# Graph attention on one core: input statistics moved up into the branch sum on VectorE, and an earlier load of x

## The chip, the cores and the metric

The kernel runs on one core of a Trainium2 chip. The metric is the device time of one execution in microseconds (us), lower is better. All times below are of this core.

## What is computed

For each of 8 graphs of 1024 nodes with 128 features: a layer norm and relu of x, a graph attention layer with 8 heads of 16 features over the adjacency, a second layer norm with gain and shift, an elu, and the residual. Cut to its core:

```python
h = jnp.maximum(_layernorm(x, axis=-1), 0.0)
Wh = (h @ W).reshape(B, N, H, HEAD_DIM)
s1 = jnp.einsum('bnhd,d->bnh', Wh, a1)
s2 = jnp.einsum('bnhd,d->bnh', Wh, a2)
e = s1[:, :, None, :] + s2[:, None, :, :] + edge_emb[adj]
e = jnp.where(e > 0, e, 0.2 * e)
e = jnp.where((adj == 0)[..., None], -1e9, e)
alpha = softmax(e, axis=2)
g = jnp.einsum('bijh,bjhd->bihd', alpha, Wh).reshape(B, N, F)
g = (g - mean(g)) * rsqrt(var(g) + 1e-5) * gamma + beta
out = x + elu(g)
```

## The kernel before

The leaky relu splits each softmax sum into two branches, e > 0 and e <= 0. For each head a 0/1 matrix `g` says where e is positive. It is made in 8 tiles of 128x1024 per head, and the tiles are shared between ScalarE (line 638, 5 or 6 tiles) and GpSimd (line 396, 2 or 3 tiles). VectorE ands it with the adjacency mask (`mask_g`, line 766), TensorE multiplies it by the values (`head`, line 539, into `acc`), and VectorE adds up three bf16 parts (`sum_parts`, line 770, into `sumg`). TensorE also makes one product per graph with the whole mask (`mterm`, line 560), kept by VectorE as `summ`. `combine` and `add_up` join the branches of the graph behind: a product `num = sumg * rho` (line 894), a subtraction `summ = summ - sumg` (line 895) and an addition `num = num + summ` (line 903), each 128x1088. The subtraction doesn't read the product; the addition reads both. `normalise` divides (lines 910 and 912), and `out_stats` takes the mean and variance for the second layer norm (lines 919 to 932).

The order of the work on each engine is written out by hand. Every engine has a function `batch(b, p, front, post, ahead)` for graph b, which goes over the 8 heads h. Three graphs are in work at a time: in graph b's turn the engines do the heads of b, the tail of graph b - 1 (`post`), the scores and values of graph b + 1 (`front`) and the input layer norm of graph b + 2 (`ahead`). Turns 1 to 5 have all three. Turns 1 to 4 are a hardware loop of two iterations of two turns. The matrix `g` has 4 buffers, so a head's tiles can start once TensorE is done with the head 4 before it.

Five steps matter below.

- VectorE at h = 0: `mask_g` of head 1, `sum_parts` of head 7 of the graph behind, then `combine` and `add_up` of graph b - 1.
- VectorE at h = 2: `mask_g` of head 3, then `keep_scores(b + 1)` (lines 829 to 835), which copies the scores of the next graph from PSUM, and then `ln_in(b + 2)`: eight bn_stats (line 795), eight bn_aggr (line 802), one addition of epsilon (line 804).
- TensorE's `score_rows` (line 513) waits for `keep_scores`. ScalarE's `rows_out` (line 649, `sT`) waits for line 513 and stands in ScalarE's queue between tiles of `g` for head 5. ScalarE's `exps` (lines 660, 662) wait for VectorE's line 857 and stand between tiles for head 7.
- GpSimd at h = 2 waits for `out_stats` (`var`, line 932) and computes inverse roots of the graph behind (lines 380 to 384). At h = 3 it makes the tiles of head 5, waits for `ln_in` (`var`, line 804), computes the inverse roots of graph b + 2 and scales its rows (`scale_rows`, line 411, signal `xr_done`). Then come the tiles of head 6.
- SyncE issues all loads but that of the adjacency. In a turn it stores the score rows, reloads them in four broadcasts of 1 MB (`s1bc`, line 312, each waits until two heads of the old scores are used up), and then loads x for graph b + 3 into `x_ln` (line 320, waits for `xr_done`).

Of the kernel before, what the change touches and what calls it, by code (L numbers as in the profile page):

```python
# [15 lines left out]
def gat_block(nc, x, adj, W, a1, a2, edge_emb, gamma, beta, out):  # L16
# [80 lines left out]
    with ctx:  # L97
# [192 lines left out]
        def _(sp):  # L290
# [6 lines left out]

            def scores_out(n, p):

                sp.wait_ge(sT_done, n + 1)  # L300
                sp.dma_start(s1_rows[p, :, :].rearrange("h (t n) -> (h t) n", n=P), sT[:, :]).then_inc(s1_st, 16)
                sp.wait_ge(s1_st, (n + 1) * 16)
                for q in range(H // 2):
                    if not is_zero(n):

                        sp.wait_ge(gen_act, count(act_tiles, n - 1, 2 * q + 1))
                        settle(sp)
                        sp.wait_ge(gen_dve, count(dve_tiles, n - 1, 2 * q + 1))
                        settle(sp)
                        sp.wait_ge(gen_pool, count(pool_tiles, n - 1, 2 * q + 1))  # L310
                        settle(sp)
# [27 lines left out]
            def batch(b, p, front, post, ahead=True):  # L339
                if front:  # L340
                    scores_out(b + 1, 1 - p)
                if ahead:
                    load_x_ln(b + 3)
                if post:
# [396 lines left out]
        def _(dve):  # L741
# [46 lines left out]

            def ln_in(n, source=x_ln, half=0):
                if half:  # L790
# [3 lines left out]
                for t in range(T):  # L794
                    v.bn_stats(stats[:, t, :], source[:, t, :]).then_inc(ln_stats, 1)
                dve.wait_ge(ln_stats, (n + 1) * T)
                settle(dve)
# [5 lines left out]
                dve.wait_ge(ln_mv, (n + 1) * T)  # L803
                v.tensor_scalar(var[:, half, :], mv[:, half, :, 1], EPS, None, ALU.add).then_inc(ln_var, 1)

            def unit_in_rest():
# [77 lines left out]

            def combine(n, p, h0=0, h1=H):

# [6 lines left out]
                r = rho[p][:, :, h0:h1].rearrange("p t (h a) -> p t h a", a=1).broadcast_to([P, T, h1 - h0, V])  # L893
                v.tensor_tensor(nm, sg[:, :, :, 0:V], r, ALU.mult).then_inc(p_rho, 1)
                v.tensor_tensor(sm, sm, sg[:, :, :, V:C], ALU.subtract).then_inc(p_sub, 1)

# [106 lines left out]
            def batch(b, p, front, post, ahead):  # L1003
                for h in range(H):
# [18 lines left out]
                    if h == 0 and post:  # L1023
                        combine(b - 1, 1 - p)
                        add_up(b - 1, 1 - p)
# [3 lines left out]
                    if h == 2:  # L1029
                        if front:  # L1030
                            keep_scores(b + 1, 1 - p)
                        if ahead:
                            ln_in(b + 2)
# [48 lines left out]
```

## Time and profile before

| what | us |
|---|---|
| median of 3 runs | 501.29 |
| lowest and highest | 501.2, 501.7 |
| the profiled execution, its own time | 504.45 |
| span of its records | 502.5 |
| VectorE busy | 448.4 |
| ScalarE busy | 430.6 |
| TensorE busy | 419.1 |
| GpSimd busy | 408.0 |

The profiled execution is 3.16 us longer than the median, and 1.95 us of its time lie outside the span. Busy times overlap. The line of an instruction is that of the code above. A busy time of GpSimd holds time in which an instruction stood still, as the rows further down show. In a row of the timeline the words in square brackets are the idle time of the engine before the instruction and what ended it.

### The profile page before, as it was taken

The numbers are of one execution on the slowest core, as the hardware profiler recorded it, in microseconds if no ns is written. First come the engines' busy times: TensorE is split into PE (matmuls) and PEld (weight loads), VectorE is DVE, ScalarE is ACT, GpSimd is POOL, SyncE is SP. The second block draws the span as 40 slices with busy tenths as digits, with TensorE's granted clock in tenths as the row PEclk, the third lists the DMA queues.
The fourth block names the chain that finished last, engine by engine and source line by source line (L and its number), as shares of the span: only waits on it lengthen the run. The fifth ranks groups of instructions, "written<-read, shape, count | busy, mean of one in ns | idle before, by whom it ended". The sixth has DMA issues, their size and how long they took to land.

```text
span 502.5 us, 15984 instructions
## 1 busy us (share of the span) xinstructions
PE 419.1 (83%) x6730; PEld 410.6 (82%) x6730; DVE 448.4 (89%) x701; ACT 430.6 (86%) x497; POOL 408.0 (81%) x234
## 2 busy tenths in 40 slices
PE   7938989989979889788988999889979999598730
PEld 7828979988979789788987989879979999598730
DVE  4286889889899999999999999999899979997895
ACT  2399699899879998999989998999979998999402
POOL 3169999999999599978999599989999896869601
PEclk9778989979999999999999799989988899799965
DMA  7490767508802774137802773137702062110021
GB/s 136 52 376 7 83 254 148 106 6 95 344 25 85 73 255 141 52 56 95 326 28 85 75 261 132 44 57 103 308 1 85 3 254 87 47 41 1 1 85 42
DMA packets 14900, 56.02 MB, mean 111 GB/s; under 512 B 1648, under 2 KB 2544, under 8 KB 10736
## 3 DMA queue, kind: packets, MB, share of 16 engines
q1 hardware_dynamic: 12656, 46.62, 24.7%
q0 software_dynamic: 2176, 8.39, 17.1%
q8 instruction: 55, 0.90, 0.7%
q14 instruction: 13, 0.11, 0.1%
HBM read 75.71 MB, written 4.46 MB: 160 GB/s over the span
## 4 chain that ended last, share of the span: by engine, by line
DVE 35%; PE 18%; issue 18%; ACT 17%; POOL 10%; DVEq 1%; ACTq 0%; POOLq 0%
ACT g L638 16%; DVE g L766 10%; PE acc L539 7%; POOL g L396 6%; DVE sumg L770 6%; PE mps L560 4%; DVE xp L875 3%; POOL rs L380 2%; PE acc L448 2%; DVE stats L919 2%; DVE fps L942 2%; PE fps L526 2%; DVE agg L912 2%; DVE xp L867 1%; POOL xn L411 1%
## 5 line engine op out<-in xcount | busy, mean ns | idle before, releaser
L638 ACT ACTIVATE g<-s1bc,bigs 128x1024 fp8e4<-128x1024 f32 x346 | 364.7, 1143 | 0.0
L396 POOL TENSOR_SCALAR g<-s1bc,bigs 128x1024 uint8<-128x1024 f32 x158 | 330.7, 2093 | 32.8 <-DMA s1bc<-s_rows 13.4
L539 PE MATMUL acc<-xp,g 128*128 128x102 bf16 x4096 | 212.8, 214 | 26.9 <-DVE g L766 15.7
L539 PEld LDWEIGHTS acc<-xp,g 128*128 128x128 fp8e4 x4096 | 206.9, 99 | 29.4 <-issue 28.3
L766 DVE TENSOR_TENSOR g<-g,mask 128x2048 uint32<-128x2048 uint32 x64 | 150.8, 2357 | 23.0 <-POOL g L396 18.6
L560 PE MATMUL mps<-xp,mask 128*128 128x136 bf16 x1536 | 118.6, 237 | 1.9 <-ACT mask L654 1.9
L560 PEld LDWEIGHTS mps<-xp,mask 128*128 128x128 fp8e4 x1536 | 113.4, 99 | 2.2 <-issue 2.2
L380 POOL TENSOR_TENSOR rs<-var,minus_half 128x8 f32<-128x8 f32 x16 | 40.0, 2502 | 46.2 <-DVE var L932 35.1
L770 DVE TENSOR_REDUCE sumg<-acc 128x272 f32<-128x816 f32 x64 | 63.8, 997 | 0.2
L484 PE MATMUL fps<-ident,xn 128*128 128x128 f32 x96 | 21.8, 313 | 10.9 <-DVE x_res L949 10.9
L484 PEld LDWEIGHTS fps<-ident,xn 128*128 128x128 f32 x96 | 17.2, 224 | 11.5 <-issue 11.5
L465 PEld LDWEIGHTS mps<-pack,adj 128*128 128x128 fp8e4 x512 | 14.4, 97 | 12.7 <-issue 12.7
L465 PE MATMUL mps<-pack,adj 128*128 128x32 bf16 x512 | 15.4, 177 | 11.1 <-ACT mask L654 7.0
L682 ACT ACTIVATE fps<-agg,shift,rs 128x128 f32<-128x128 f32 x56 | 22.0, 451 | 1.0 <-POOL shift L384 1.0
L875 DVE TENSOR_TENSOR xp<-xp 128x2176 f32<-128x2176 f32 x8 | 22.9, 2860 | 0.0
L687 ACT ACTIVATE e_out<-fps 128x1024 f32<-128x1024 f32 x7 | 7.2, 1025 | 16.7 <-DVE fps L944 16.7
L485 PE MATMUL fps<-ident,shift 128*128 128x128 f32 x96 | 21.2, 307 | 0.0
L867 DVE TENSOR_TENSOR xp<-fps,xp 128x1024 f32<-128x1024 f32 x16 | 18.7, 1213 | 2.6 <-PE fps L526 2.6
L785 DVE SCALAR_TENSOR_TENSOR summ<-wsum,lone,mps 128x136 f32<-128x136 f32 x64 | 19.9, 352 | 1.3
L526 PE MATMUL fps<-w_sb,hT 128*128 128x128 f32 x128 | 16.1, 279 | 5.6 <-DVE expo L852 5.6
L878 DVE TENSOR_TENSOR xp<-xp 128x2176 f32<-128x2176 f32 x8 | 20.3, 2537 | 0.0
L526 PEld LDWEIGHTS fps<-w_sb,hT 128*128 128x128 f32 x128 | 14.9, 192 | 6.2 <-issue 6.2
(80 smaller groups left out, 363.3 us busy)
## 6 DMA issues: line engine op xcount, KB each, us to landing
s1bc<-s_rows SPq DMA_DIRECT2D x32, 1024.0 KB, 6.4
adj<-in_adj_dram POOLq DMA_DIRECT2D x8, 1024.0 KB, 13.8
x_res<-in_x_dram SPq DMA_DIRECT2D x9, 512.0 KB, 3.7
x_ln<-in_x_dram SPq DMA_DIRECT2D x7, 512.0 KB, 6.6
out_dram<-x_res SPq DMA_DIRECT2D x7, 512.0 KB, 2.8
out_dram<-x_res SPq DMA_DIRECT2D x2, 256.0 KB, 2.0
s_rows<-sT SPq DMA_DIRECT2D x8, 32.0 KB, 4.9
w_sb<-in_L_gnn_W_dram SPq DMA_DIRECT2D x1, 64.0 KB, 3.5
```

Of the source, the lines that this page charges most:

```text
L380: pool.tensor_tensor(rs[:, half, :], var[:, half, :], minus_half[:, :], ALU.pow).then_inc(roots, 1)
L396: pool.tensor_scalar(gu8[:, h % NG, j, :], s1bc[:, h, :], BIG, bigs2[p][:, j, h:h + 1], ALU.mult, ALU.add).then_inc(gen_pool, 1)
L465: last = nc.tensor.matmul(mps_flat[:, w:w + P // R], adj_j[:, t, k, :, r], pack[:, :], start=True, stop=True)
L484: nc.tensor.matmul(fps[:, t * P:(t + 1) * P], xn[:, t, :], ident[:, :], start=True, stop=False)
L526: last = nc.tensor.matmul(fps[:, t * F:(t + 1) * F], hT[:, t * P:(t + 1) * P], w_sb[:, :], start=True, stop=True)
L539: last = nc.tensor.matmul(acc[h % 2][:, t, 0:CP].rearrange("p (a c) -> p a c", a=PARTS), g8[:, h % NG, j, t * P:(t + 1) * P], xp16[p][:, j ...
L560: last = nc.tensor.matmul(mterm_bank(q)[:, c, :].rearrange("p (h c) -> p h c", h=H), mask8[p][:, j, t * P:(t + 1) * P], xp16[p][:, j, :, a ...
L638: nc.scalar.activation(g8[:, h % NG, j, :], s1, ACT.Relu, bias=bigs2[p][:, j, h:h + 1], scale=BIG, saturate=False).then_inc(gen_act, 1)
L766: v.tensor_tensor(g[:, h % NG, :, :], g[:, h % NG, :, :], mask[p][:, :, :], ALU.bitwise_and).then_inc(g_done, 1)
L770: v.tensor_reduce(sumg[p][:, :, h, :], acc[h % 2][:, :, 0:CP].rearrange("p t (a c) -> p t c a", a=PARTS), axis=AX.X, op=ALU.add).then_inc( ...
L867: v.tensor_tensor(q[:, :, c * V:c * V + DH], wh, f.broadcast_to([P, T * H, DH]), ALU.mult).then_inc(values_done, 1)
L875: v.tensor_tensor(w[1], w[0], up[0], ALU.subtract).then_inc(rest1, 1)
```

## The change

`ln_in` is split into `row_stats` (the wait for x and the eight bn_stats) and `row_moments` (the eight bn_aggr and the addition of epsilon). In turns 1 to 5 `row_stats(b + 2)` now stands between the product and the subtraction of the branches, and `row_moments(b + 2)` between the subtraction and the addition, at h = 0. Turn 0, where no graph is behind, keeps `ln_in(2)` at h = 2. On SyncE the load of x for graph b + 3 goes ahead of the third and fourth broadcast of the score rows, behind the same wait for `xr_done`. No instruction of an engine is added or taken away, and neither is a transfer.

```diff
-            def scores_out(n, p):
+            def scores_out(n, p, halfway=None):
...
                 for q in range(H // 2):
+                    if q == 2 and halfway:
+                        halfway()
...
                 if front:
-                    scores_out(b + 1, 1 - p)
-                if ahead:
-                    load_x_ln(b + 3)
+                    scores_out(b + 1, 1 - p, (lambda: load_x_ln(b + 3)) if ahead else None)
...
-            def ln_in(n, source=x_ln, half=0):
+            def row_stats(n, source=x_ln, half=0):
...
                 for t in range(T):
                     v.bn_stats(stats[:, t, :], source[:, t, :]).then_inc(ln_stats, 1)
+
+            def row_moments(n, half=0):
+
                 dve.wait_ge(ln_stats, (n + 1) * T)
...
+            def ln_in(n, source=x_ln, half=0):
+                row_stats(n, source, half)
+                row_moments(n, half)
...
-            def combine(n, p, h0=0, h1=H):
+            def combine(n, p, h0=0, h1=H, between=None):
...
                 v.tensor_tensor(nm, sg[:, :, :, 0:V], r, ALU.mult).then_inc(p_rho, 1)
+                if between:
+                    between()
                 v.tensor_tensor(sm, sm, sg[:, :, :, V:C], ALU.subtract).then_inc(p_sub, 1)
...
                     if h == 0 and post:
-                        combine(b - 1, 1 - p)
+                        combine(b - 1, 1 - p, between=(lambda: row_stats(b + 2)) if ahead else None)
+                        if ahead:
+                            row_moments(b + 2)
                         add_up(b - 1, 1 - p)
...
-                        if ahead:
+                        if ahead and not post:
                             ln_in(b + 2)
```

VectorE in the first turn of the loop, at h = 0, before (`p_rho` and `p_sub` are the signals of product and subtraction):

```order
L894 TENSOR_TENSOR num<-sumg,rho 128x1088 [waits summ_done]
L895 TENSOR_TENSOR summ<-summ,sumg 128x1088
L903 TENSOR_TENSOR num<-num,summ 128x1088 [waits p_sub,p_rho]
L759 REGISTER_ALU
L763 REGISTER_ALU [waits gen_dve,gen_act]
L766 TENSOR_TENSOR g<-g,mask 128x2048 [waits gen_pool]
```

The same place after the change:

```order
L901 TENSOR_TENSOR num<-sumg,rho 128x1088 [waits summ_done]
L793 ISA
L795 BN_STATS stats<-x_ln 128x6 [waits x_ln_ld]
L795 BN_STATS stats<-x_ln 128x6 x7
L904 TENSOR_TENSOR summ<-summ,sumg 128x1088
L799 ISA
L805 BN_AGGR mv<-stats 128x2 [waits ln_stats,ln_shift]
L805 BN_AGGR mv<-stats 128x2 x7
L807 TENSOR_SCALAR var<-mv 128x8 [waits ln_mv]
L912 TENSOR_TENSOR num<-num,summ 128x1088 [waits p_sub,p_rho]
```

Seventeen instructions now stand ahead of the addition, and with it ahead of `mask_g` of heads 2 and 3, of `out_stats` and of `keep_scores`. They no longer stand ahead of `mask_g` of head 4.

SyncE in turn 0, before:

```order
L312 DMA s1bc<-s_rows 128x2048 [waits s1_st,gen_act,gen_dve,gen_pool]
L312 DMA s1bc<-s_rows 128x2048 [waits gen_act,gen_dve,gen_pool] x3
L320 DMA x_ln<-in_x_dram 128x2x512 [waits xr_done]
L331 DMA x_res<-in_x_dram 128x2x512 [waits ln_done]
```

And after, at the same place:

```order
L314 DMA s1bc<-s_rows 128x2048 [waits s1_st,gen_act,gen_dve,gen_pool]
L314 DMA s1bc<-s_rows 128x2048 [waits gen_act,gen_dve,gen_pool]
L322 DMA x_ln<-in_x_dram 128x2x512 [waits xr_done]
L314 DMA s1bc<-s_rows 128x2048 [waits gen_act,gen_dve,gen_pool] x2
L333 DMA x_res<-in_x_dram 128x2x512 [waits ln_done]
```

The load of x moved two broadcasts up, and the third and fourth broadcast now stand behind its wait.

## Rows read from the trace of the kernel before

**Rows 1.** The page, part 1: busy us (share of the span) and instructions.

```profile
PE 419.1 (83%) x6730; PEld 410.6 (82%) x6730; DVE 448.4 (89%) x701; ACT 430.6 (86%) x497; POOL 408.0 (81%) x234
```

**Rows 2.** Stretches of one turn each: PE, PEld, DVE, ACT, POOL busy; clock, DMA, GB/s.

```profile
154.40:210.90 56.50, 48.56 (x833) 47.32 (x831) 54.91 (x85) 54.40 (x63) 49.18 (x28) 1.00 0.48 125
...
324.00:380.50 56.50, 49.42 (x774) 48.75 (x772) 53.99 (x85) 53.46 (x62) 53.03 (x28) 0.91 0.45 113
```

**Rows 3.** Waits, 154.4 to 210.9: waiter, awaited, us in total, times, longest.

```profile
DVE mv L802 <- DVE stats L795: 0.3, 1, 0.3
...
ACT e_out L687 <- DVE fps L944: 1.7, 1, 1.7
```

**Rows 4.** Timeline of VectorE in turn 2: start us, duration us, engine, line, instruction.

```profile
155.51 1.29 DVE L894 TENSOR_TENSOR num<-sumg,rho 128x1088 f32<-128x1088 f32 x1
156.72 2.12 DVE L895 TENSOR_TENSOR summ<-summ,sumg 128x1088 f32<-128x1088 f32 x1
158.95 2.02 DVE L903 TENSOR_TENSOR num<-num,summ 128x1088 f32<-128x1088 f32 x1
160.89 2.27 DVE L766 TENSOR_TENSOR g<-g,mask 128x2048 uint32<-128x2048 uint32 x1
...
164.58 1.78 DVE L912 TENSOR_TENSOR agg<-num,rden 128x1024 f32<-128x1024 f32 x1
...
173.60 1.64 DVE L795 BATCH_NORM_STATS2 stats<-x_ln 128x6 f32<-128x128 f32 x8
175.49 0.64 DVE L802 BATCH_NORM_AGGREGATE mv<-stats 128x2 f32<-128x6 f32 x8 [0.26 <-DVE stats L795]
...
176.44 2.34 DVE L766 TENSOR_TENSOR g<-g,mask 128x2048 uint32<-128x2048 uint32 x1
...
185.39 2.29 DVE L766 TENSOR_TENSOR g<-g,mask 128x2048 uint32<-128x2048 uint32 x1
...
190.78 2.45 DVE L766 TENSOR_TENSOR g<-g,mask 128x2048 uint32<-128x2048 uint32 x1
```

**Rows 5.** Timeline of GpSimd in turn 2.

```profile
155.46 2.24 POOL L396 TENSOR_SCALAR g<-s1bc,bigs 128x1024 uint8<-128x1024 f32 x1
157.80 2.03 POOL L396 TENSOR_SCALAR g<-s1bc,bigs 128x1024 uint8<-128x1024 f32 x1
...
176.43 1.67 POOL L380 TENSOR_TENSOR rs<-var,minus_half 128x8 f32<-128x8 f32 x1 [1.70 <-DVE var L804]
...
179.12 1.90 POOL L411 TENSOR_TENSOR xn<-x_ln,rs 128x1024 f32<-128x1024 f32 x1
...
184.24 1.12 POOL L396 TENSOR_SCALAR g<-s1bc,bigs 128x1024 uint8<-128x1024 f32 x1
```

**Rows 6.** Timeline of TensorE in turn 2: the step that waits for the kept scores.

```profile
173.49 0.27 PE L513 MATMUL fps<-ident,s1n 128*72 128x128 f32 x1 [1.38 <-DVE s1n L833]
```

**Rows 7.** Timeline of ScalarE in turn 2: score rows, exponentials, the last tiles of head 7.

```profile
174.39 0.27 ACT L649 ACTIVATE sT<-fps 64x128 f32<-64x128 f32 x1
...
185.44 0.32 ACT L660 ACTIVATE xp<-expo 128x64 f32<-128x64 f32 x1 [0.39 <-DVE expo L857]
...
187.97 2.18 ACT L638 ACTIVATE g<-s1bc,bigs 128x1024 fp8e4<-128x1024 f32 x2
```

**Rows 8.** Timeline of VectorE in turn 1.

```profile
97.95 1.28 DVE L895 TENSOR_TENSOR summ<-summ,sumg 128x1088 f32<-128x1088 f32 x1
...
102.29 2.29 DVE L766 TENSOR_TENSOR g<-g,mask 128x2048 uint32<-128x2048 uint32 x1 [1.02 <-POOL g L396]
...
128.88 2.29 DVE L766 TENSOR_TENSOR g<-g,mask 128x2048 uint32<-128x2048 uint32 x1 [1.20 <-POOL g L396]
```

**Rows 9.** Timeline of SyncE in turn 2: third broadcast, load of x.

```profile
181.59 0.32 SPq L312 DMA_DIRECT2D s1bc<-s_rows  x1
...
190.99 0.40 SPq L320 DMA_DIRECT2D x_ln<-in_x_dram  x1
```

**Rows 10.** The page, part 6: issues, KB each, median us to landing.

```profile
x_ln<-in_x_dram SPq DMA_DIRECT2D x7, 512.0 KB, 6.6
```

## The prediction

> **What bounds the kernel now.** I read the busy shares first [rows 1]: VectorE leads with 448.4 us, ScalarE follows with 430.6. A share of 89% alone says little, so next I cut the span at the product of the branches, which comes every 56.5 us, and read one stretch per turn [rows 2]. In turn 2 VectorE is busy 54.91 of 56.50 us and ScalarE 54.40. Then the waits of that stretch [rows 3]: VectorE waits there only for results of its own, never for another engine, while ScalarE waits 1.7 us for VectorE once. So in turns 2 to 4 VectorE sets the pace, and ScalarE is right behind it. Turns 1 and 5 are different: VectorE stands 1.02 and 1.20 us for GpSimd in turn 1 [rows 8], and GpSimd is busy 53.03 us in turn 5 [rows 2].
>
> Last I read the timelines of turn 2 side by side, because the change moves work past other engines' waits. The question at each is by how much the thing that VectorE waits for was early.
>
> **What is removed.** Two short holes on VectorE. Before the first bn_aggr it idles 0.26 us for its own bn_stats, and between the end of the subtraction (156.72 + 2.12 = 158.84) and the addition (158.95) there are 0.11 us [rows 4]. With other work in between both go: 0.37 us a turn, 1.85 us in five turns. This is the gain that the code promises, and if VectorE alone counted it would be the result.
>
> The Trainium skill, page "VectorE: DVE Perf Modes", section on the DRAIN, speaks against this: it says that a semaphore after each of eight copies cost nothing over one at the end. By that rule nothing is gained by filling and the sum of this part is 0 instead of 1.85 us. The two holes of [rows 4] speak for the trace here, at least behind short instructions.
>
> **What is moved on VectorE.** The eight bn_stats, eight bn_aggr and the addition of epsilon take from 173.60 to 176.44, that is 2.84 us [rows 4]; at the new place 2.84 - 0.37 = 2.47. Everything between h = 0 and `keep_scores` comes later by some D, everything from `mask_g` of head 4 on comes earlier by 2.84 - D if nothing else holds it.
>
> D isn't 2.47, because the instructions around hold each other up. The subtraction takes 2.12 us in turn 2 and 1.28 in turn 1 [rows 4, 8], while GpSimd's tile takes 1.12 alone (184.24 in [rows 5]) and 2.24 beside the product (155.46 in [rows 5]). The starts and ends fit a picture of turns: when VectorE reads two tensors of SBUF it and GpSimd don't run together. The tile of 155.46 ends at 157.70, and the subtraction ends 1.14 us behind that. The time lost this way before is 2.12 - 1.28 = 0.84 for the subtraction, 2.02 - 1.28 = 0.74 for the addition, and about 1.78 - 1.2 = 0.58 for the division of line 912 (1.2 is an estimate from the 1.28 for a slightly larger tile), 2.16 in all. The row of 1.65 us of bn_stats leaves GpSimd room. After the product it would run the tiles that end at 157.70 and, starting at 157.80 and taking 1.12, at 158.92. The subtraction is ready at 156.72 + 1.56 = 158.28 (1.56 is the 1.64 of bn_stats less the overlap with what follows), so it waits 0.64. GpSimd is then a tile or so ahead and is probably through when line 912 comes. The addition of epsilon and the addition of the branches meet the next tile or just miss it: 0 to 0.4 and 0 to 1.12. So D is at least 2.47 - 2.16 + 0.64 = 0.95 and at most 2.47 - 2.16 + 0.64 + 1.52 = 2.47. I take 1.7, the middle, since whether the tile is met hangs on less than 0.1 us.
>
> **Who is behind the moved work.** `keep_scores` is D later. TensorE already waits 1.38 us for it at line 513 [rows 6], so it comes D later too. The score rows would then be free at 173.49 + 0.27 + about 0.1 = 173.86, and ScalarE takes them at 174.39: 0.53 us of slack [rows 6, 7]. Behind this wait in ScalarE's queue are its tiles of heads 5, 6 and 7. On the way there are 0.39 us of waiting at the exponentials, and the last tile of head 7 ends at 187.97 + 2.18 = 190.15, with VectorE coming for it at 190.78, which is 0.63, or 0.58 less the signal [rows 4, 7]. So the arm over ScalarE arrives D - (0.53 + 0.39 + 0.58) = D - 1.5 later than now: between -0.55 and +0.97, and +0.2 at D = 1.7.
>
> The arm over GpSimd is as tight. It starts the roots of the output norm D later, but no longer waits 1.70 us for the input's variance [rows 5], which comes early now. Its second tile of head 6 ends at 184.24 + 1.12 = 185.36, and VectorE comes for it at 185.39 [rows 4, 5], so there is nothing to spare: D - 1.7, from -0.75 to +0.77, and 0 at 1.7. Its instructions also meet other VectorE instructions than before; one met badly costs up to one `mask_g`, 2.3 us less the 1.12 it would have run, so some 1.2 more.
>
> The arm of VectorE alone, D - 2.84, is at -1.1. The latest of the three sets the turn: ScalarE's, +0.2 us. In turns 2 to 4 that is **+0.6 us**.
>
> **Turns 1 and 5.** In turn 1 the moved block stands ahead of a wait of 1.02 us for GpSimd [rows 8] and fills it, and the 1.20 us at head 6 shrink with GpSimd's gap-free start. Against that the subtraction, which lost nothing there, now waits about 0.64 us and the addition of epsilon about 0.4. I take 1.02 + 1.20 - 0.64 - 0.4 = 1.2 less the 0.3 for a worse meeting at line 903, so **-0.9 us**; bounds -2.2 (both stalls gone) and +1.0 (both stay and both new waits come). Turn 5 has GpSimd nearly full [rows 2] and loses as much as it wins there, so I take **0**, bounds -1.0 and +1.5, the 1.5 being the 0.64 and the late start at D = 2.47.
>
> **The load of x.** It was issued at 190.99 and lands in 6.6 us, at 197.6 [rows 9, 10]; the new first reader in the next turn comes at 155.51 + 56.5 + 1.2 = 213.2. It would be in time without moving. At the new place it waits for `xr_done`, 179.12 + 1.90 = 181.02, while the third broadcast was issued at 181.59 [rows 5, 9], so the broadcast is late by at most what GpSimd is late, under 2 us, and its rows are used in the next turn only: 0. Without that cover each us would come out 1:1 on ScalarE's tiles.
>
> **The sum.** -0.9 + 0.6 + 0 = -0.3 us. On the profiled execution that is 504.45 - 0.3 = 504.15, and on the median, 3.16 us lower, 501.29 - 0.3 = **501.0 us**. About 0.2%, 1.0 us, is what a measurement of this kernel can tell from no change.
>
> **Rivals.**
> *The tile is missed, and VectorE's gain comes through.* D is near 0.95: three turns at -0.55 are -1.65, turn 1 gives -0.9, turn 5 -0.5, so -3.05 and 498.2 us. For it: VectorE is the fullest engine, and the lost 2.16 us in the three instructions are there to be had. Against: it needs the good meeting in every turn. The turns repeat one another closely, so it will be all of them or none.
> *The tile is met, and ScalarE is late at head 7.* D near 2.47: three times +0.97 is +2.9, turn 5 adds up to 1.5, turn 1 takes 0.9, so +3.5 and 504.8 us. It decides at D = 1.5 in turns 2 to 4; place and price are the wait of `mask_g` for head 7 on ScalarE's tiles, behind the late score rows. For it: the arms over ScalarE and GpSimd both have slack below 1.8 us for a block of 2.84.
> *The holes are no real cost.* The short holes turn up elsewhere, as the skill's rule has it, and the meetings balance: 501.3.
>
> **How the numbers follow.** The forecast case, both effects nearly equal, -1.9 to +1.3 us, has 0.39, of which 0.12 is faster by over 0.2%, 0.23 within and 0.04 slower. The full gain has 0.25, the late ScalarE 0.28, no effect 0.08. Faster 0.12 + 0.25 = 0.37, within 0.23 + 0.08 = 0.31, slower 0.04 + 0.28 = 0.32. Range: 497.8, a little past the full gain, to 504.8, the late ScalarE. Since both signs hold much, the forecast's own range is 499.4 to 502.6.
>
> **What the new profile would show.** Right: no hole ahead of bn_aggr and of the addition; subtraction of about 1.9 us; line 513 some 1.7 us later behind the product of the branches than the 17.98 us of now; ScalarE waiting for the score rows instead of for the exponentials; no wait of GpSimd for the input's variance; in turn 1 no wait at head 2. Wrong: if the turn gets shorter by over 1 us, D was small; if VectorE waits for GpSimd at head 6 or ScalarE at head 7 in turns 2 to 4, the late case holds; if bn_stats waits for x, the load's cover was misread.

## The result, and the profile after

| | median us | lowest, highest | executions |
|---|---|---|---|
| before | 502.47 | 501.17, 505.23 | 20 |
| after | 503.94 | 501.73, 506.93 | 20 |

The ratio after to before is 1.0034, with a 95% interval of 1.0019 to 1.0049: the change makes the kernel slower, by about 1.5 to 1.7 us. The forecast had 0.3 us faster; the measured direction is the other one. The median of before is now taken from 20 executions, which moved it from 501.29 us to 502.47. The profiled execution of after took 506.93 us with a span of 505.0 us, against 504.45 and 502.5 before.

The page of after, part 1, to be read against [rows 1]:

```profile
PE 426.5 (84%) x6730; PEld 418.5 (83%) x6730; DVE 439.2 (87%) x701; ACT 430.6 (85%) x497; POOL 409.1 (81%) x234
```

VectorE does the same 701 instructions in 9.2 us less busy time, and still the span is 2.5 us longer. So the time that VectorE saved is real, and it stands idle for more than it saved. The waits of all engines over the whole span of after say for whom. Each line has the waiting engine, tile and line, what it waited for, then us in total, times, and the longest:

```profile
POOL rs L380 <- DVE var L941: 38.3, 7, 18.1
DVE g L766 <- POOL g L396: 32.7, 16, 4.3
...
POOL rs L380 <- DVE var L807: 5.7, 3, 3.8
...
DVE mv L805 <- DVE stats L795: 0.3, 1, 0.3
```

Before, VectorE waited 18.6 us for GpSimd's tiles in the whole span; now it waits 32.7. The hole ahead of bn_aggr is left in turn 0 alone, where nothing was moved.

Where in a turn this happens shows in the timeline of VectorE in turn 2 of after, to be read against [rows 4]. Lines have moved: 901 is the product, 904 the subtraction, 912 the addition, 840 the largest score that line 513 of TensorE waits for.

```profile
156.24 1.29 DVE L901 TENSOR_TENSOR num<-sumg,rho 128x1088 f32<-128x1088 f32 x1
157.44 1.64 DVE L795 BATCH_NORM_STATS2 stats<-x_ln 128x6 f32<-128x128 f32 x8
159.00 1.28 DVE L904 TENSOR_TENSOR summ<-summ,sumg 128x1088 f32<-128x1088 f32 x1
160.19 0.64 DVE L805 BATCH_NORM_AGGREGATE mv<-stats 128x2 f32<-128x6 f32 x8
160.87 0.34 DVE L807 TENSOR_SCALAR var<-mv 128x8 f32<-128x8 f32 x1
161.11 1.28 DVE L912 TENSOR_TENSOR num<-num,summ 128x1088 f32<-128x1088 f32 x1
...
170.53 0.17 DVE L941 TENSOR_SCALAR var<-mv 128x8 f32<-128x8 f32 x1
170.79 2.29 DVE L766 TENSOR_TENSOR g<-g,mask 128x2048 uint32<-128x2048 uint32 x1
...
174.30 0.27 DVE L840 TENSOR_REDUCE s1n<-s2n 128x8 f32<-128x64 f32 x1
...
174.78 2.28 DVE L766 TENSOR_TENSOR g<-g,mask 128x2048 uint32<-128x2048 uint32 x1
...
179.59 2.29 DVE L766 TENSOR_TENSOR g<-g,mask 128x2048 uint32<-128x2048 uint32 x1 [0.57 <-POOL g L396]
...
188.34 2.29 DVE L766 TENSOR_TENSOR g<-g,mask 128x2048 uint32<-128x2048 uint32 x1 [4.27 <-POOL g L396]
```

No hole is left between the product and the addition, and the subtraction and the addition take 1.28 us each, as short as in any profile here. `mask_g` of head 4 starts 18.54 us behind the product, before it was 20.93. From there on VectorE is early: it stands 0.57 us for GpSimd at head 5, and 4.27 us at head 6.

From the product to `mask_g` of head 6 before took 185.39 - 155.51 = 29.88 us in turn 2, and now 188.34 - 156.24 = 32.10, which is 2.22 more. The whole turn, from product to product, went from 56.52 to 58.74 us, also 2.22 more. In the other turns, too, the two differences are equal:

| turn | product to head 6, before | after | more | whole turn, before | after | more |
|---|---|---|---|---|---|---|
| 1 | 32.14 | 32.77 | 0.63 | 58.77 | 59.40 | 0.63 |
| 2 | 29.88 | 32.10 | 2.22 | 56.52 | 58.74 | 2.22 |
| 3 | 29.68 | 30.02 | 0.34 | 56.31 | 56.65 | 0.34 |
| 4 | 29.69 | 29.87 | 0.18 | 56.23 | 56.41 | 0.18 |
| 5 | 30.49 | 30.50 | 0.01 | 56.94 | 56.96 | 0.02 |

So everything behind head 6 is as long as it was, and the loss of 3.4 us in these five turns is made ahead of it. Two thirds of it lie in turn 2. Turn 6, which the change doesn't touch, was 1.0 us shorter in this execution (57.15 to 56.15); with the order of before on VectorE it took 57.15 us in one profile and 56.00 in another (e2), so this part isn't the change's.

The timeline of GpSimd in turn 2 shows the chain that VectorE waits for. First the rows of before that [rows 5] doesn't show, with the `mask_g` of head 3 and the output variance beside them:

```profile
169.30 0.17 DVE L932 TENSOR_SCALAR var<-mv 128x8 f32<-128x8 f32 x1
169.56 1.68 POOL L380 TENSOR_TENSOR rs<-var,minus_half 128x8 f32<-128x8 f32 x1 [3.41 <-DVE var L932]
169.57 2.34 DVE L766 TENSOR_TENSOR g<-g,mask 128x2048 uint32<-128x2048 uint32 x1
172.09 0.20 POOL L384 TENSOR_TENSOR shift<-mv,nrs 128x8 f32<-128x8 f32 x1
181.11 3.04 POOL L396 TENSOR_SCALAR g<-s1bc,bigs 128x1024 uint8<-128x1024 f32 x1
```

And in after:

```profile
170.79 3.83 POOL L380 TENSOR_TENSOR rs<-var,minus_half 128x8 f32<-128x8 f32 x1 [3.22 <-DVE var L941]
174.72 0.24 POOL L382 TENSOR_SCALAR nrs<-rs 128x8 f32<-128x8 f32 x1
175.04 2.08 POOL L384 TENSOR_TENSOR shift<-mv,nrs 128x8 f32<-128x8 f32 x1
177.23 2.33 POOL L396 TENSOR_SCALAR g<-s1bc,bigs 128x1024 uint8<-128x1024 f32 x2
179.64 3.77 POOL L380 TENSOR_TENSOR rs<-var,minus_half 128x8 f32<-128x8 f32 x1
183.50 0.24 POOL L382 TENSOR_SCALAR nrs<-rs 128x8 f32<-128x8 f32 x1
183.82 0.20 POOL L384 TENSOR_TENSOR shift<-mv,nrs 128x8 f32<-128x8 f32 x1
183.98 1.90 POOL L411 TENSOR_TENSOR xn<-x_ln,rs 128x1024 f32<-128x1024 f32 x1
```

GpSimd still idles 3.22 us for the output variance. From there on it never idles. The wait of 1.70 us for the input's variance is gone, as forecast, but three of its small steps now last as if they stood still while VectorE runs a `mask_g`. Line 380 takes 3.83 and 3.77 us where it took 1.68 and 1.67, and line 384 takes 2.08 where it took 0.20. The shift of line 384 ends at 177.12, 0.06 us behind `mask_g` of head 4 (177.06). The two roots end at 174.62 and 183.41, which is 1.54 and 1.53 us behind `mask_g` of heads 3 and 5 (173.08 and 181.88), nearly the 1.67 us that a root takes when nothing holds it. The first of these meetings isn't new: before, root and `mask_g` of head 3 also started together (169.56 and 169.57), but there the root ran through.

The steps that meet differ by turn. In turns 3 and 4 of after both roots and the shift run through; there the two tiles of head 5 take 4.47 us instead of 2.33, and these turns lose little.

The load of x was in time: no bn_stats of turns 1 to 5 waits for it.

### The profile page after: what moved, and what is told of

The parts are those of the page before. It is cut to its first block, busy times and chain, and to the rows that moved or that the text cites. A ratio compares the mean times of both kernels' runs of the same rounds, so it can differ in the third digit from the quotient of the medians.

```text
span 505.0 us, 15982 instructions
## 1 busy us (share of the span) xinstructions
PE 426.5 (84%) x6730; PEld 418.5 (83%) x6730; DVE 439.2 (87%) x701; ACT 430.6 (85%) x497; POOL 409.1 (81%) x234
## 4 chain that ended last, share of the span: by engine, by line
DVE 33%; PE 22%; issue 19%; ACT 16%; POOL 9%; DVEq 0%; ACTq 0%; POOLq 0%
ACT g L638 14%; DVE g L766 9%; PE acc L539 8%; POOL g L396 7%; DVE sumg L770 6%; PE mps L560 4%; DVE xp L882 3%; PE fps L484 2%; PE fps L485 2%; PE acc L448 2%; DVE x_res L958 2%; DVE stats L928 2%; DVE fps L951 2%; POOL rs L380 1%; PE fps L504 1%
## 5 line engine op out<-in xcount | busy, mean ns | idle before, releaser
L396 POOL TENSOR_SCALAR g<-s1bc,bigs 128x1024 uint8<-128x1024 f32 x158 | 325.7, 2061 | 35.9 <-DMA s1bc<-s_rows 12.9
L539 PE MATMUL acc<-xp,g 128*128 128x102 bf16 x4096 | 216.9, 216 | 25.9 <-DVE g L766 13.2
L539 PEld LDWEIGHTS acc<-xp,g 128*128 128x128 fp8e4 x4096 | 210.7, 101 | 28.8 <-issue 27.7
L766 DVE TENSOR_TENSOR g<-g,mask 128x2048 uint32<-128x2048 uint32 x64 | 149.4, 2334 | 36.0 <-POOL g L396 32.7
L380 POOL TENSOR_TENSOR rs<-var,minus_half 128x8 f32<-128x8 f32 x16 | 43.3, 2706 | 44.5 <-DVE var L941 38.3
L484 PE MATMUL fps<-ident,xn 128*128 128x128 f32 x96 | 25.3, 356 | 18.1 <-DVE x_res L958 18.1
L484 PEld LDWEIGHTS fps<-ident,xn 128*128 128x128 f32 x96 | 20.6, 265 | 18.8 <-issue 18.8
L485 PE MATMUL fps<-ident,shift 128*128 128x128 f32 x96 | 24.3, 346 | 0.0
L485 PEld LDWEIGHTS fps<-ident,shift 128*128 128x128 f32 x96 | 20.4, 262 | 0.0
L504 PE MATMUL fps<-w_s,hT 128*128 128x16 f32 x128 | 17.2, 277 | 1.2 <-ACT hT L643 1.2
```

The lines of the kernel that those rows point to most:

```text
L380: pool.tensor_tensor(rs[:, half, :], var[:, half, :], minus_half[:, :], ALU.pow).then_inc(roots, 1)
L396: pool.tensor_scalar(gu8[:, h % NG, j, :], s1bc[:, h, :], BIG, bigs2[p][:, j, h:h + 1], ALU.mult, ALU.add).then_inc(gen_pool, 1)
L484: nc.tensor.matmul(fps[:, t * P:(t + 1) * P], xn[:, t, :], ident[:, :], start=True, stop=False)
L485: last = nc.tensor.matmul(fps[:, t * P:(t + 1) * P], shift[:, 0, t:t + 1].broadcast_to([P, P]), ident[:, :], start=False, stop=True)
L504: nc.tensor.matmul(fps[:, t * 2 * H:(t + 1) * 2 * H], hT[:, t * P:(t + 1) * P], w_s[:, :], start=True, stop=True)
L539: last = nc.tensor.matmul(acc[h % 2][:, t, 0:CP].rearrange("p (a c) -> p a c", a=PARTS), g8[:, h % NG, j, t * P:(t + 1) * P], xp16[p][:, j ...
```

## The experiments

Two theories stood against each other. **G**: the chain on GpSimd from the output variance to the tiles of head 6 sets the turn, because its small steps now meet `mask_g`. **S**: ScalarE is late behind the score rows, which is the arm that the prediction took for the latest. Beside them, **X**: the earlier load of x costs the time. "Turns 1 to 5" below is the time from the product of turn 1 to that of turn 6 in the profiled execution. It leaves out turn 0, since the first product came anywhere from 93.7 to 97.0 us in the profiles of these kernels. It is 284.8 us before and 288.2 after. It is one execution each, and two profiles of one kernel (e7 and e11) differ by 2.5 us in it, so small differences of it say nothing. The ratios are to executions of before that were measured beside each run (medians 502.88 to 503.18 us), not to the 502.47 above.

| run | median us | ratio to before | 95% interval | turns 1 to 5 |
|---|---|---|---|---|
| e1 part on VectorE | 504.13 | 1.0016 | 0.9992 to 1.0040 | 288.2 |
| e2 part on SyncE | 502.13 | 0.9979 | 0.9948 to 1.0010 | 284.3 |
| e3 input roots first | 503.07 | 0.9986 | 0.9962 to 1.0010 | 284.0 |
| e4 moments back | 505.60 | 1.0041 | 1.0013 to 1.0069 | 287.8 |
| e5 8 bn_stats more | 503.40 | 0.9981 | 0.9944 to 1.0017 | 286.4 |
| e6 tile to head 4 | 503.27 | 0.9993 | 0.9962 to 1.0025 | 285.8 |
| e7 the same, on before | 501.22 | 0.9954 | 0.9917 to 0.9990 | 285.3 |
| e8 e3 from turn 2 on | 502.98 | 0.9986 | 0.9956 to 1.0016 | 285.2 |
| e9 full change again | 503.95 | 1.0028 | 0.9991 to 1.0064 | 288.4 |
| e10 3 bn_stats more | 505.51 | 1.0053 | 1.0024 to 1.0083 | 290.7 |
| e11 e7 again | 500.85 | 0.9958 | 0.9932 to 0.9984 | 282.8 |
| e12 e3 and e6 together | 505.36 | 1.0036 | 1.0007 to 1.0065 | 288.3 |
| e13 head 6 first | 500.96 | 0.9954 | 0.9934 to 0.9974 | 286.2 |
| e14 e2 and e7 together | 501.47 | 0.9971 | 0.9948 to 0.9994 | 284.9 |

### The two parts alone

e1 puts the load of x back and leaves the rest of the change:

```diff
-                    scores_out(b + 1, 1 - p, (lambda: load_x_ln(b + 3)) if ahead else None)
+                    scores_out(b + 1, 1 - p)
+                if ahead:
+                    load_x_ln(b + 3)
```

> Only the part on VectorE: the load of x goes back behind the fourth broadcast. Theory G (the chain on GpSimd from the output variance to the second tile of head 6 got later, because its small steps now meet mask_g): the load has no part in it, so this is as slow as the full change, ratio 1.001 to 1.005, and VectorE waits 2 to 4 us at head 6 in each of turns 1 to 5. Theory X (the earlier load, through its wait or its traffic, costs the time): ratio 1.000, and the waits at head 6 are those of before.

The profile of e1 agrees with that of the full change: turns of 59.39, 58.78, 56.66, 56.43 and 56.97 us, and VectorE waits 4.27 us at head 6 in turns 1 and 2. The waits in turns 3 to 5 are 2.41, 2.29 and 2.52 us. The ratio alone, 1.0016, would not settle it, since its interval holds 1.

e2 is the kernel before with the part on SyncE alone (the first two pieces of the change's diff and the call in `batch`).

> Only the part on SyncE: x is loaded ahead of the third broadcast, VectorE is as before. Theory G: no difference, ratio 0.999 to 1.001. Theory X: ratio 1.002 to 1.005, with ScalarE or GpSimd waiting for s1bc.

Ratio 0.9979, and turns of 58.83, 56.55, 55.64, 56.27 and 56.99 us, with VectorE's waits at the same places as before. X is out: the earlier load alone costs no more than 0.1% by the interval, and e1 shows the full loss of turns 1 to 5 without it. That it costs nothing beside the rest is read from the equal profiles, not from a ratio.

The full change once more, beside e10 to e12:

> The full change again, beside the next three on the same chip. Both theories: ratio 1.001 to 1.005 and VectorE's waits at head 6 of 4.3, 4.3, 2.4, 2.4 and 2.5 us in turns 1 to 5 as in its first profile. If these waits came by chance, they differ from execution to execution.

It came out at 1.0028, with an interval that just holds 1, and the waits at head 6 were again 4.28, 4.28, 2.42, 2.42 and 2.52 us. The two roots and the shift of GpSimd also have the same times as in after, within 0.02 us, in every one of the five turns, and in e1 too. So in the changed kernel it isn't left to chance which of these steps meets a `mask_g`.

### Taking the chain apart

e3 leaves VectorE and SyncE as in the full change and moves the roots of the input on GpSimd ahead of its wait:

```diff
+            def input_roots(b):
+                pool.wait_ge(ln_var, b + 3)
+                pool.wait_ge(hT_ps, b + 2)
+                inverse_roots(b + 2, 0, ln_roots, ln_neg, ln_shift)
+                scale_rows(b + 2)
...
                     if h == 2 and post:
+                        if ahead:
+                            input_roots(b)
                         pool.wait_ge(p_var, b)
...
-                    if h == 3 and ahead:
-                        pool.wait_ge(ln_var, b + 3)
-                        pool.wait_ge(hT_ps, b + 2)
-                        inverse_roots(b + 2, 0, ln_roots, ln_neg, ln_shift)
-                        scale_rows(b + 2)
+                    if h == 3 and ahead and not post:
+                        input_roots(b)
```

> The full change, and on GpSimd in turns 1 to 5 the inverse roots of the input and the scaling of its rows (4.5 us) stand ahead of the wait for the output variance, where it idles 3.2 to 3.9 us. Theory G: the chain from the output variance to the tiles of head 6 loses these 4.5 us, the wait at head 6 goes, and VectorE's own saving shows: 0.37 us a turn and some lost lock time, ratio to before 0.993 to 0.998. Theory S (ScalarE is late behind the score rows, as the prediction had it): GpSimd's order is of no matter, ratio stays at 1.002 to 1.005.

The waits for GpSimd at head 6 are gone in turns 2 to 5, and these turns take 55.45, 56.26, 55.58 and 56.18 us, shorter than before and after. Turn 1 got longer, to 60.55 us: GpSimd has no idle time there, and VectorE waits 4.60 us at head 5. Over five turns that is 4.1 us less than the full change. S expected no effect of GpSimd's order and falls for the full change. But with GpSimd's chain out of the way VectorE now waits for ScalarE at head 7, 1.10, 0.76, 1.06 and 0.40 us in turns 2 to 5. The measured ratio, 0.9986, lies between what the two had named, nearer to G's 0.998. The timeline of GpSimd in turn 3 of e3 shows the new order: the root of the input and the scaling first, the root of the output (224.91) behind them. The tiles of heads 5 and 6 follow.

```profile
219.94 2.38 POOL L380 TENSOR_TENSOR rs<-var,minus_half 128x8 f32<-128x8 f32 x1
222.42 0.24 POOL L382 TENSOR_SCALAR nrs<-rs 128x8 f32<-128x8 f32 x1
222.75 0.20 POOL L384 TENSOR_TENSOR shift<-mv,nrs 128x8 f32<-128x8 f32 x1
222.91 1.89 POOL L411 TENSOR_TENSOR xn<-x_ln,rs 128x1024 f32<-128x1024 f32 x1
224.91 3.64 POOL L380 TENSOR_TENSOR rs<-var,minus_half 128x8 f32<-128x8 f32 x1
```

e8 is e3 with the old order in turn 1 (`if ahead and b > 1`).

> As e3, but turn 1, where GpSimd has no idle time ahead of the output roots and waited 4.6 us were caused at head 5, keeps the order of the full change. Theory G: turn 1 is back at 59.4 us from 60.5, turns 2 to 5 stay at 55.5 to 56.3, ratio to before 0.994 to 0.999, 1 us below e3.

Turn 1 is back at 59.40 us with its 4.27 at head 6. Turns 2 to 5 came out at 56.71, 56.93, 56.04 and 56.14, two of them above what was expected, and the ratio is that of e3. So the 1 us wasn't found. In turns 2 and 3, the two long ones, VectorE's addition of epsilon to the output variance took 1.29 us instead of 0.17, and ended 0.02 us behind GpSimd's scaling of the rows (170.72 and 170.70 in turn 2). So the reordered steps seem to hold VectorE up there.

e4 takes half of the moved block back:

```diff
-                        if ahead:
-                            row_moments(b + 2)
...
                         if ahead and not post:
                             ln_in(b + 2)
+                        elif ahead:
+                            row_moments(b + 2)
```

> The full change, but bn_aggr and the addition of epsilon stay at h = 2 behind keep_scores; only the eight bn_stats stand between product and subtraction. Theory G: 0.9 us without a two-tensor read stand ahead of mask_g of head 4 again, so GpSimd's short steps there have room; the wait at head 6 is 1 to 2 us shorter than with the full change, ratio 0.998 to 1.002. Theory S: the delay of keep_scores shrinks by 0.9 us, ratio 1.000 to 1.002, and ScalarE's wait for the score rows shrinks with it.

The waits at head 6 shrink to 2.41, 1.20, 1.20, 1.20 and 2.51 us, as G has it, but the ratio, 1.0041, is a miss for both. In turn 2 of e4 `mask_g` of head 6 starts 184.70 - 154.18 = 30.52 us behind the product, 0.64 more than before. Still it isn't VectorE's own work that is longer, since it waits 1.20 us for GpSimd there. GpSimd's first root and its shift run through, but two later steps don't, the root of the input (1.67 before) and the scaling of the rows (1.90 before):

```profile
174.09 3.63 POOL L380 TENSOR_TENSOR rs<-var,minus_half 128x8 f32<-128x8 f32 x1
178.29 3.94 POOL L411 TENSOR_TENSOR xn<-x_ln,rs 128x1024 f32<-128x1024 f32 x1
```

G had said that the short steps have room there. Other steps met `mask_g` instead. Turns 3 and 4 show the same two steps at 3.62 or 3.63 and 3.94 to 4.03 us. With a smaller part of the change moved, turns 2 to 5 are each 0.6 to 0.9 us longer than before.

e6 moves one of GpSimd's tiles from behind the wait for the output variance to ahead of it, and one of ScalarE's the other way. The same line on the kernel before is e7, and once more e11:

```diff
-    POOL_MID = [3, 2, 3, 2, 3, 2, 2, 2]
+    POOL_MID = [3, 2, 3, 2, 4, 2, 1, 2]
```

> The full change, and in turns 1 to 6 GpSimd makes 4 tiles of head 4 instead of 3 and 1 tile of head 6 instead of 2; ScalarE the other way round. The tile goes from behind the wait for the output variance to ahead of it. Theory G: the wait at head 6 is 1.2 us shorter in turns 2 to 5, GpSimd's idle time ahead of the output roots shrinks by as much, ratio to before 0.995 to 1.001. If not GpSimd's chain but its total load counted: no difference to the full change, ratio 1.003.

> The kernel before with the same exchange of tiles. Theory G: in turns 2 to 4 VectorE waited for nobody there, so nothing is to be had, ratio 0.998 to 1.002; with it e6 less e7 tells how far the chain alone explains the full change. If the exchange helps this kernel as much as it helps the changed one, it says nothing on the change.

> e7 again, the kernel before with a tile of GpSimd moved from head 6 to head 4: its 0.995 rested on 12 executions. If it is real, the ratio is 0.993 to 0.999; if it came from the uneven start, 0.998 to 1.002.

On the changed kernel VectorE's waits at head 6 fall from 4.27 to 3.06 us in turns 1 and 2, and from 2.4 to 1.2 in turn 3: one tile less, 1.12 us and its gap. In turn 4 it is ScalarE for which VectorE then waits at head 6, 1.30 us. The ratio to before is 0.9993. But the same line on the kernel before gives 0.9954 and 0.9958, faster than before by 2 us. It helps both by about 0.4%, so e6 says little on the change that e3 and e13 don't say, and G's expectation that nothing was to be had in the kernel before was wrong. Turns 1 to 5 took 285.3 and 282.8 us in the two profiles. One part of the gain shows in both: G had looked at turns 2 to 4, but in turn 5 of before VectorE waits 1.30 us for GpSimd at head 6. That wait is gone in e7 and e11, and turn 5 takes 55.73 and 55.88 us instead of 56.94. Where the rest comes from isn't settled.

e13 moves only the two tiles of head 6, to ahead of the roots of the input:

```diff
                 for h in range(H):
-                    if h < H - 2:
+                    if h == 4 and post and ahead:
+                        pass
+                    elif h < H - 2:
                         gen(b, p, h + 2)
                     elif front:
                         gen(b + 1, 1 - p, h + 2 - H)
+                    if h == 3 and post and ahead:
+                        gen(b, p, 6)
```

> The full change, but on GpSimd in turns 1 to 5 the two tiles of head 6 stand ahead of the input roots and the scaling of the rows instead of behind them. Nothing else of the chain is touched, its waits and its meetings with VectorE included. Theory G: the tiles are ready 4.5 to 6 us earlier, VectorE's wait at head 6 goes in all turns; what remains are tiles of head 7, which come as late as before; ratio to before 0.995 to 1.000. If the wait at head 6 moves to head 7 instead, ratio 1.001 to 1.005: GpSimd's load counts, not its order.

Ratio 0.9954, with an interval of 0.9934 to 0.9974: with these two tiles in another place the changed kernel is faster than the kernel before. The waits of VectorE in turn 2 of e13:

```profile
177.56 2.29 DVE L770 TENSOR_TENSOR g<-g,mask 128x2048 uint32<-128x2048 uint32 x1 [0.57 <-POOL g L396]
182.09 2.29 DVE L770 TENSOR_TENSOR g<-g,mask 128x2048 uint32<-128x2048 uint32 x1
190.85 2.29 DVE L770 TENSOR_TENSOR g<-g,mask 128x2048 uint32<-128x2048 uint32 x1 [3.29 <-POOL g L396]
```

Head 6 (182.09) waits no more. Part of the wait has gone to head 7 (190.85), 3.3 us in turns 1 and 2 and 1.4 to 1.6 in turns 4 and 5. So both halves of the expectation are partly right: with the two tiles ahead of the roots the loss of the full change is gone, and what is left of the wait, now at head 7, is for GpSimd's tiles again.

Two things are left open here. Turns 1 to 5 of this profile took 286.2 us, 2.0 less than the full change but 1.4 more than before, so the profile doesn't show where the kernel gains on before; turns 0 and 6, in which this edit does nothing, were 1.5 us shorter each. And the same order of GpSimd's work wasn't run on the kernel before, nor was that of e3. The tile of e6 helped both kernels alike, and an exchange that helps both would not be a remedy for the change alone. What ties the loss to GpSimd's chain is therefore the waits at head 6 and their equality with the loss of each turn, more than the ratio of e13.

### Work added where the block stood

e5 adds to the full change eight bn_stats that nobody needs, right behind `keep_scores`. e10 adds three.

```diff
                         if ahead and not post:
                             ln_in(b + 2)
+                        elif ahead:
+                            for t in range(8):
+                                v.bn_stats(junk[:, t, :], w_sb[:, :])
```

> The full change, and VectorE does 8 more bn_stats (on the weights, into a tile that nobody reads) behind keep_scores in turns 1 to 5, 1.56 us a turn or 7.8 us in all: work that reads one tensor, where the block stood before. Theory G with its cause (GpSimd's short steps stand still behind mask_g of heads 4 and 5 because the pause ahead of them went): the steps run through, VectorE's wait at head 6 shrinks by about what was added, and the time stays at that of the full change, ratio 1.001 to 1.006. If VectorE itself sets the pace in all turns: 7.8 us more, ratio 1.016 to 1.019.

> The full change with 3 extra bn_stats (0.58 us) instead of 8 behind keep_scores. In turns 1 and 2 of the full change GpSimd's step of line 384 starts 0.26 us behind the start of mask_g of head 4 and takes 2.08 instead of 0.20 us. Theory G: with 0.58 us more ahead of mask_g it takes 0.20 again, the wait at head 6 of turns 1 and 2 falls from 4.3 to about 2.4 us, turn 2 takes 56.5 to 58.0 instead of 58.7, ratio 0.998 to 1.003. If VectorE set the pace: turn 2 at 59.3.

With e5 VectorE does 7.8 us more work, and the ratio to before is 0.9981, turns 1 to 5 taking 286.4 us instead of 288.2. Added work on the fullest engine didn't make the kernel slower, so VectorE's own work doesn't set these turns. The timeline of GpSimd in turn 2 of e5:

```profile
168.69 3.83 POOL L381 TENSOR_TENSOR rs<-var,minus_half 128x8 f32<-128x8 f32 x1 [3.88 <-DVE var L942]
172.62 0.25 POOL L383 TENSOR_SCALAR nrs<-rs 128x8 f32<-128x8 f32 x1
172.95 0.20 POOL L385 TENSOR_TENSOR shift<-mv,nrs 128x8 f32<-128x8 f32 x1
173.26 4.24 POOL L397 TENSOR_SCALAR g<-s1bc,bigs 128x1024 uint8<-128x1024 f32 x2
177.58 1.67 POOL L381 TENSOR_TENSOR rs<-var,minus_half 128x8 f32<-128x8 f32 x1
179.34 1.55 POOL L383 TENSOR_SCALAR nrs<-rs 128x8 f32<-128x8 f32 x1
```

The shift is back at 0.20 us and the second root at 1.67, and the wait at head 6 is 2.42 us instead of 4.27. In turns 3 and 4 it is gone. Most of what these two steps gave back was lost at the next ones: the two tiles of head 5 take 4.24 us instead of 2.33, and line 383 (382 in after) takes 1.55 instead of 0.24. From the output variance to `mask_g` of head 6 it is 17.08 us, against 17.81 in after. So the pause shortened the chain by 0.7 us; the rest of the shorter wait is VectorE arriving later.

e10 was to be the finer cut, and it missed. The shift did fall to 0.20 us, as said. But the next step ran into `mask_g` in its place, as the timeline of GpSimd in turn 2 of e10 shows:

```profile
173.13 0.20 POOL L385 TENSOR_TENSOR shift<-mv,nrs 128x8 f32<-128x8 f32 x1
173.44 4.49 POOL L397 TENSOR_SCALAR g<-s1bc,bigs 128x1024 uint8<-128x1024 f32 x2
178.01 3.77 POOL L381 TENSOR_TENSOR rs<-var,minus_half 128x8 f32<-128x8 f32 x1
```

The two tiles of head 5 take 4.49 us instead of 2.33, the root takes 3.77 again, and the wait at head 6 stays at 4.28. Turn 2 took 59.42 us, close to the 59.3 that the other theory had named, but not for its reason: that theory has VectorE set the pace, and VectorE stood 4.28 us for GpSimd. Of the 0.68 us more than in after, 0.37 were there at the output variance, ahead of the added work (the subtraction took 2.11 us instead of 1.28, the division 1.23 instead of 1.77), and the chain from the variance to head 6 took 18.11 us instead of 17.81.

### Both remedies, and what stands behind the chain

> e3 and e6 together: full change, input roots ahead of the wait in turns 1 to 5, a tile of GpSimd from head 6 to head 4. Theory G: VectorE waits for GpSimd nowhere in turns 2 to 5, ScalarE's tiles set the pace at 55.5 to 56.3 us a turn, ratio 0.993 to 0.998; if ScalarE's queue is already the bound in e3, no better than e3, 0.998.

1.0036, no better than the full change. Turn 1 took 61.33 us and turns 2 to 5 took 56.16, 56.59, 57.12 and 57.10, where 55.5 to 56.3 was expected. VectorE waits for GpSimd nowhere at head 6 in turns 2 to 5, but at head 5 it does in turns 3 to 5 (0.81, 0.58 and 0.68 us), and at heads 6 and 7 it waits for ScalarE, as its timeline in turn 2 of e12 shows:

```profile
184.83 2.29 DVE L771 TENSOR_TENSOR g<-g,mask 128x2048 uint32<-128x2048 uint32 x1 [1.08 <-ACT g L643]
...
191.51 2.38 DVE L771 TENSOR_TENSOR g<-g,mask 128x2048 uint32<-128x2048 uint32 x1 [1.21 <-ACT g L643]
```

And ScalarE had waited for the score rows, here in its timeline in turn 4:

```profile
288.47 0.27 ACT L654 ACTIVATE sT<-fps 64x128 f32<-64x128 f32 x1 [1.76 <-PE fps L518]
```

ScalarE waits there for 1.64, 0.88, 1.76 and 1.62 us in turns 2 to 5 of e12, and not at all in turns 2 to 5 of the full change (after and e9; once, 0.80 us, in e1). So the path of S exists, and here it is in the way of VectorE. The moved block isn't alone in it: the exchanged tile takes a tile of head 4 from ahead of ScalarE's wait and puts one of head 6 behind it. In e11, where VectorE is as before, ScalarE waits for the score rows too, 0.35, 0.68 and 0.51 us in turns 2, 4 and 5. How much of e12 is the one and how much the other wasn't separated.

e14 joins the two edits that don't touch VectorE, the earlier load and the tile, on the kernel before.

> The kernel before with the tile from head 6 to head 4 (e7, e11) and with the earlier load of x (e2), VectorE as before. e2 and e7 don't touch each other, so the ratio should be that of e7, 0.992 to 0.997. If the load of x costs nothing in any arrangement, no difference between e14 and e11.

0.9971, inside the intervals of e7 and e11. No effect of the load shows. The fastest kernels of the study are e11, e13 and e7, at 500.85 to 501.22 us, and their intervals overlap. The measurement can't rank them.

## Why the prediction was wrong, point by point

The step that failed is the arm over GpSimd. The prediction gave GpSimd's meetings with other instructions of VectorE up to 1.2 us, and then left them out of its sum, where turns 2 to 4 go by ScalarE's arm at +0.2 us each. The runs show that GpSimd's chain set turn 2 and turn 1: +2.22 and +0.63 us, with VectorE standing 4.27 us for it at head 6 in both.

**What is removed.** Right. Both holes went: 0.26 and 0.11 us were idle before and aren't now. The rule that the Trainium skill gives for copies (page "VectorE: DVE Perf Modes", the section on the DRAIN), that a semaphore costs nothing extra, doesn't describe these places.

**The shift D of `keep_scores`.** Mis-sized. The prediction had 0.95 to 2.47 and took 1.7. From the product to line 833 it was 173.12 - 155.51 = 17.61 us before, and to line 840 it is 174.30 - 156.24 = 18.06 now, so D is 0.45 in turn 2. The same sum gives 0.78, 0.79 and 0.73 in turns 1, 3 and 4; only in turn 5 it is 1.72. The terms that failed are the 0 to 1.12 us for the addition of the branches, which took 1.28 us in all five turns, and in turns 2 and 3 the 0.64 for the subtraction. It took 1.28 there, and 1.78 to 1.87 in turns 1, 4 and 5, near the 1.9 that was forecast. In turn 2 GpSimd had waited 0.45 us for TensorE and began a tile only 0.12 us ahead of the subtraction (159.00), and it was the tile that stood still:

```profile
158.88 2.31 POOL L396 TENSOR_SCALAR g<-s1bc,bigs 128x1024 uint8<-128x1024 f32 x1 [0.45 <-PE acc L539]
```

The 0.58 us of the division wasn't won in turn 2: it took 1.77 us where it had taken 1.78. In turns 4 and 5 it took 1.23, which bears out the estimated 1.2.

**The arm over ScalarE.** At D = 0.45 its formula gives D - 1.5 = -1.05, so it doesn't bind, and in the full change it didn't: ScalarE waits for the score rows in none of turns 2 to 5. The prediction's likeliest case made this arm the latest. That choice doesn't come from D, since D - 1.5 is above D - 1.7 for any D; it comes from leaving GpSimd's meetings out.

**The arm over GpSimd.** Here the working failed. D - 1.7 and 1.2 more for a bad meeting give at most -0.05 us at D = 0.45; measured were +2.22 in turn 2. In turn 2 three steps met `mask_g`, not one, and each cost more than 1.2: +2.15 (line 380, 3.83 to 1.68), +1.88 (line 384, 2.08 to 0.20) and +2.10 (line 380 again, 3.77 to 1.67). The step of 0.20 us that started 0.26 us behind the start of a `mask_g` of 2.28 us took 2.08. The estimate took the price of a tile, 2.3 less the 1.12 that it would have run, for steps that are no tiles. The right price stood in the trace of before, in turns that the prediction didn't read side by side: in turn 5 the two roots take 3.68 and 3.63 us. On the other side stand -1.70 for the wait that went, -1.92 for a tile of head 6 (3.04 us at 181.11 before, 1.12 now) that meets nothing now, and -0.9 on two steps of line 382. The sum is +6.13 - 4.52 = +1.6, close to the 1.7 by which the chain from the output variance to head 6 grew, from 185.39 - 169.30 = 16.1 us to 188.34 - 170.53 = 17.8. With the product to the variance now 0.5 longer that makes the 2.22. The first of the three meetings was there before and went GpSimd's way; that it would now go the other way couldn't be read from the old trace, and no run shows why it did.

**Turns 1 and 5.** -0.9 and 0 were forecast, +0.63 and +0.02 came. The stall of 1.02 us at head 2 of turn 1 did go, one of 0.48 at head 5 came, and that at head 6, which was to shrink, grew from 1.20 to 4.27. That turn 5 came out at its 0 is in part luck: D was 1.72 there, and VectorE's wait for GpSimd at head 6 grew from 1.30 to 2.51.

**The load of x.** Right in the cost: none shows. The third broadcast was to be late by under 2 us. In turn 2 it was issued 186.87 - 156.24 = 30.63 us behind the product instead of 26.08, so 4.55 us late. Nobody waited for it.

**The rivals.** The first rival had D near 0.95 and took that for the full gain, 498.2 us. Its condition came about in turns 2 to 4, and the gain didn't: VectorE got to head 6 early and stood there. The second rival named the right sign and GpSimd as one of two tight arms, but put place and price on ScalarE and head 7. Its price, +3.5 us, is about what turns 1 to 5 lost in the profile, 3.4, by luck: its D of 2.47 wasn't reached in any turn, and the median lost 1.5.

## What to carry to other kernels

Work moved away from a place brings what stands behind it forward, onto other work of the neighbour. Here the 2.84 us left the place ahead of `mask_g` of head 4. GpSimd's two tiles of head 5 had ended there (172.40 to 174.73 us in turn 2), and in turn 2 its shift, in turns 3 and 4 those two tiles, then met the earlier `mask_g`. Before moving work off the fullest engine's late part, list what the engine next to it does in that stretch and how much each of its steps costs if it meets the next long two-tensor instruction. That price goes by the length of the long one, not of the step: 1.88 to 2.15 us beside a `mask_g` of 2.29. When a saving shows up as less busy time and a longer span, compare the distance from a fixed instruction to each later one in both traces. It points to the first place where the gain turned into a wait. There a change of order on the other engine is worth a try (e3, e13), on both kernels, so that it can be told what it mends.

## What was not expected of the hardware

A two-tensor `mask_g` (2.28 us) and a step of GpSimd of 1.67 us that start within 0.01 us of each other came out in two ways, each the same in all three profiles of the moved block, with the earlier load or without (after, e9, e1). In turn 2 of after both start at 170.79 and GpSimd's takes 3.83 us. In turn 4 both start at 286.20:

```profile
286.20 1.67 POOL L380 TENSOR_TENSOR rs<-var,minus_half 128x8 f32<-128x8 f32 x1 [3.86 <-DVE var L941]
286.20 2.34 DVE L766 TENSOR_TENSOR g<-g,mask 128x2048 uint32<-128x2048 uint32 x1
```

What decides between them wasn't tried. An added pause isn't worth what its size says: 0.58 us more made the chain of turn 2 longer by 0.3 (e10), 1.56 us more shortened it by 0.7 (e5).
